# The x1 rows of the last phase loaded by GpSimd instead of SyncE

**Profiler page.** One profiled execution on the slowest core, in us unless ns is written; L12 is line 12 of the kernel. 1 busy time (PEld: TensorE's weight loads), 2 busy tenths in 40 slices (PEclk: granted clock), 3 DMA queues, 4 the chain that ended last, 5 costly groups with the idle time before them and its releaser, 6 DMA issues.

```text
span 792.7 us, 11159 instructions; the slowest of 8 cores (783.9 to 792.7 us)
## 1 busy us (share of the span) xinstructions
PE 634.4 (80%) x3767; PEld 339.8 (43%) x3767; DVE 292.3 (37%) x678; ACT 252.9 (32%) x443; POOL 142.0 (18%) x270
## 2 busy tenths in 40 slices
PE   0770525767888788889999999999999989999920
PEld 0750324635545555534444444444444433444410
DVE  3452468666788786300020020020020113454332
ACT  1040276466677766400020020020020113543332
POOL 1100000800000000067434442323233210000000
PEclk9995667889999999999999999999999998999975
DMA  7999423996336320369999998686699696999998
GB/s 192 182 150 152 116 106 133 174 248 175 136 107 227 121 113 9 134 93 156 162 209 156 127 184 105 77 172 80 85 267 188 99 226 175 308 284 308 290 299 332
DMA packets 60543, 135.91 MB, mean 171 GB/s; under 512 B 11876, under 2 KB 45094, under 8 KB 55334
## 3 DMA queue, kind: packets, MB, share of 16 engines
q0 software_dynamic: 42176, 42.48, 40.6%
q1 hardware_dynamic: 18312, 92.72, 36.4%
HBM read 131.49 MB, written 46.16 MB: 224 GB/s over the span
## 4 chain that ended last, share of the span: by engine, by line
PE 62%; DMA 16%; DVE 10%; issue 6%; ACT 3%; SPq 2%; DVEq 1%; POOL 0%; ACTq 0%; POOLq 0%
PE pffn L582 31%; DMA y<-x1r 8%; PE pff L519 7%; PE pffn L589 4%; PE pffn L608 4%; PE pconv L479 3%; DMA bias_scr<-blo 2%; DMA lbuf<-wk 2%; PE ptr L498 2%; DVE n2fm L744 2%; DVE ya L826 2%; DMA x1r<-x_scr 2%; ACT ya L982 1%; DMA gq<-gateq 1%; PE psq L415 1%
## 5 line engine op out<-in xcount | busy, mean ns | idle before, releaser
L582 PE MATMUL pffn<-lbuf,n2fm 128*128 128x512 bf16 x1120 | 242.5, 379 | 1.2 <-DVE fst L863 1.2
L377 POOL DMA_DIRECT2D lbuf<-wk x224 | 118.8, 582 | 479.6 <-PE pff L519 184.9
L582 PEld LDWEIGHTS pffn<-lbuf,n2fm 128*128 128x128 bf16 x1120 | 109.5, 98 | 133.6 <-issue 1.7
L883 DVE TENSOR_SCALAR_CACHE_REDUCE fst<-pffn 128x512 f32<-128x512 f32 x40 | 27.7, 692 | 258.5 <-PE pffn L593 258.1
L1010 ACT ACTIVATE fjunk<-fst 128x512 bf16<-128x512 f32 x40 | 25.2, 630 | 257.6 <-DVE fst L883 257.6
L608 PE MATMUL pffn<-lbuf,n2fm 128*128 128x512 bf16 x256 | 56.9, 380 | 4.5 <-DMA lbuf<-wk 4.5
L608 PE MATMUL pffn<-w,n2fm 128*128 128x512 bf16 x256 | 58.9, 390 | 0.0
L519 PE MATMUL pff<-lbuf,n2fm 128*128 128x512 bf16 x256 | 56.6, 379 | 1.1 <-DVE fst L863 1.1
L826 DVE SCALAR_TENSOR_TENSOR ya<-xb,ds,pconv 128x512 f32<-128x512 f32 x64 | 47.1, 737 | 19.5 <-PE pconv L479 13.3
L915 DVE TENSOR_TENSOR x1r<-fr,x1r 128x1024 f32<-128x1024 f32 x32 | 37.1, 1220 | 42.6 <-DMA x1r<-x_scr 36.7
L479 PE MATMUL pconv<-tb,n2fm 128*128 128x512 bf16 (+3 forms) x256 | 49.1, 317 | 0.1
(11 more groups left out here) (187 smaller groups left out, 607.5 us busy)
## 6 DMA issues: line engine op xcount, KB each, us to landing
lbuf<-wk POOLq DMA_DIRECT2D x224, 128.0 KB, 9.3
xb<-u SPq DMA_DIRECT2D x8, 2048.0 KB, 10.9
x_scr<-xb SPq DMA_DIRECT2D x8, 2048.0 KB, 7.5
x1r<-x_scr SPq DMA_DIRECT2D x8, 2048.0 KB, 12.1
y<-x1r SPq DMA_DIRECT2D x32, 512.0 KB, 13.4
f_scr<-fst SPq DMA_DIRECT2D x48, 256.0 KB, 7.2
fr<-f_scr SPq DMA_DIRECT2D x8, 1536.0 KB, 18.9
lbuf<-lora_a POOLq DMA_DIRECT2D x4, 1024.0 KB, 22.3
```

Source lines behind the costliest of these rows:

```text
L377: g.dma_start(out=lbuf[:, 512 * f:512 * f + 512], in_=wk[P * f:P * f + P, col0:col0 + 512]).then_inc(d_w[f], 16)
L582: i = t.matmul(out=pffn[t2][:, :], lhsT=fmcol(f, t2), rhs=lbuf[:, 512 * f:512 * f + 512], start=(f == 0), stop=False)
```

**Timings so far.**

| | before |
|---|---|
| median of 3 runs | 794.6 us (791.89 to 797.23) |
| the profiled execution: time / span of its slowest core | 794.23 us / 792.7 us |
| spans of the 8 cores | 783.9 to 792.7 us |
| TensorE (PE) busy | 634.4 us (80%) |
| VectorE (DVE) busy | 292.3 us (37%) |
| ScalarE (ACT) busy | 252.9 us (32%) |
| GpSimd (POOL) busy | 142.0 us (18%) |
| moved by DMA | 135.91 MB, mean 171 GB/s |
| 640 to 793 us alone | 42.72 MB, mean 279 GB/s |

**Task.**

```python
x = x + layernorm(s4_convolution(layernorm(x)))      # the result is called x1
x = x + layernorm(layernorm(x1) @ kernel + bias + lora(layernorm(x1)))   # here x is x1
# x: [1, 8192, 4096] float32; kernel: [4096, 4096] float32
```

**Modification.** The six loads of x1 for tiles 2 to 7, with the wait for the buffer's y stores ahead of each, move from the program of SyncE to the end of the program of GpSimd. They get semaphores of their own, and VectorE waits for these from tile 2 on.

```diff
+        d_x1late = [sem("d_x1late0"), sem("d_x1late1")]
...
                 if t2 + 2 < TT:
                     load_f(t2 + 2)
-                    s.wait_ge(d_yout[t2 % 2], 16 * NQ * (t2 // 2 + 1))
-                    s.dma_start(out=x1r[t2 % 2][:, :], in_=x1_scr[P * (t2 + 2):P * (t2 + 3), :]).then_inc(d_x1in[t2 % 2], 16)
...
+            for t2 in range(2, TT):
+                g.wait_ge(d_yout[t2 % 2], 16 * NQ * (t2 // 2))
+                g.dma_start(out=x1r[t2 % 2][:, :], in_=x1_scr[P * t2:P * (t2 + 1), :]).then_inc(d_x1late[t2 % 2], 16)
...
-                v.wait_ge(d_x1in[t2 % 2], 16 * (t2 // 2 + 1))
+                if t2 < 2:
+                    v.wait_ge(d_x1in[t2], 16)
+                else:
+                    v.wait_ge(d_x1late[t2 % 2], 16 * (t2 // 2))
```

**Estimate beforehand.** The prediction took the kernel to be bound by transfers where the change acts. From 794.6 us it took off 3.6 us for six dips and added 1 us at the end, giving 792.0 us, with a range of 780 to 801 us.

**Outcome.** About level: a run takes 0.48% less time than it did.

The changed kernel takes 792.32 us, the kernel before 796.39 us (medians of all 20 runs each); the ratio is 0.9952, with a 95% interval of 0.993 to 0.9974. That is 3.8 us at 794.6 us. (Runs in which one die ran at a lower clock are in these medians, but not in any ratio, interval or mean of cores' spans here.)

The account below looks back on a forecast made before the run.

Parts of the forecast that it names:

- That the phase is bound by transfers: Last phase: each tile moves 5.77 MB in about 18.3 us, 315 GB/s; TensorE is not the limit.
- What was lost is a dip at each handover: Last phase, six handovers: 190 to 223 GB/s in two microseconds against 301, costing 0.5 to 0.7 us each.
- SyncE's blockade: Last phase: SyncE stood 73.6 us in six waits ahead of x1 loads, unable to issue the next tile's stores.
- The term of 3.6 us: Six handovers of the last phase: the gain from removing their transfer dips, about 3.6 us.
- The term of 1 us at the end: Kernel's end: last x1 load shares engines with the next stores, leaving less to cover the last additions; costs 1 us.
- The sum: Whole kernel: 794.6 - 3.6 + 1 = 792.0 us.
- That the x1 loads come late: Last phase: loads beside stores arrive about 2 us later each over six tiles, giving 805 us; slower by over 1%: 0.15.
- That mixed loads and stores move more per microsecond: Last 110 us: some 10% more moved per microsecond, giving 784 us; faster by over 1%: 0.30.

**Why the prediction was right in size and wrong in cause.**

**The main cause.** With the x1 loads in a queue of their own, loads and stores move at once, and the eight cores move more bytes per microsecond in the steady part of the last phase, from 32 to 112 us after VectorE's first addition of x1: 314 and 318 GB/s in two profiles of the change, 298 and 296 in two of the kernel before. In the kernel before, loads moved alone in 54% of these microseconds (at 277 GB/s) and stores alone in 22% (at 315); in the change it was 5% and 1%, and both moved in 94%. What x1 now runs beside is stores: 81 GB/s of y moved while an x1 load did, 25 before. Two runs show that this is the queue and not the wait. With the x1 loads on GpSimd's queue and SyncE still waiting for the stores (75.6 us in six waits), the rate was 310 GB/s and the time 0.9967 (0.9941 to 0.9993) of that before. With everything in SyncE's one queue, in an order in which it doesn't wait ahead of the x1 loads, loads again moved alone in 54% of the time and the rate was 300 GB/s; the time was 1.0058 (1.0028 to 1.0089), which is no clean comparison, since that order is slower at the start and the end of the phase. With the loads on ScalarE's queue the rate was 315 GB/s and the time 0.9971 (0.9947 to 0.9995), so it needn't be GpSimd's. This accounts for at most half of the 3.8 us: the mean of the eight cores' spans fell by 1.5 and 1.9 us only, and the rest, a slowest core nearer to the others, stays open. Loads and stores interleaved in one queue were not tried; that both moved at 330 GB/s in the 24% of microseconds in which they met in the old queue speaks for the mixing rather than the number of queues, but doesn't show it.

**That the phase is bound by transfers: right.** TensorE does the same work in both (634.4 and 634.2 us busy), and in the steady part the DMA engines were busy for a share of 0.965 to 0.990 in every profile.

**The step that failed: "What was lost is a dip at each handover", put down to SyncE's blockade.** The dips were real: over all cores, the two microseconds after an x1 load is issued moved 193 and 190 GB/s before. But after the change they still moved only 247 and 254 GB/s, and with the x1 loads on their own queue and the wait kept 227 GB/s, so the wait made only a part of the dip. And the dips are the smaller part of what was lost: by these rates (an estimate), four of them, filled as far as they were, make up about a third of the bytes gained from 32 to 112 us. The other part is that stores issued behind an x1 load had to let it pass in the one queue. The x1 load itself did not start earlier in a queue of its own: its first packet started 3.3 and 3.1 us after the issue, 2.4 and 2.5 us before.

**The term of 3.6 us: too small.** At the measured rates 80 us of the old kernel's traffic take 80 x (1 - 298/314) = 4.1 us less, or 5.0 us with 318 GB/s. The six dips, taken as wholly filled in the forecast, gave some 6 x 2 x (247 - 193)/298 = 2.2 us of this kind; the mixing elsewhere gave the rest.

**The term of 1 us at the end: right in kind, too small.** From 112 us after the first addition to the last data the rate fell from 355 to 304 and 292 GB/s, as the y stores of tile 6 no longer wait behind the last x1 load and so no longer cover the last additions. What was left to move there, 5.06 and 4.45 MB per core, took 16.6 and 15.1 us; at 355 GB/s it would have taken 2.4 and 2.6 us less. With the last x1 load alone back in SyncE's stream, ahead of those stores, the rate there was 344 GB/s, the slowest core moved 384 and 413 GB/s up to its end, and the kernel took 791.03 us, 0.9936 (0.9912 to 0.996) of before; its lead over the change itself is within the intervals. Another 1.1 and 0.4 us went at the start (281 and 291 GB/s from 10 to 32 us, 296 before).

**The sum: right, and partly by luck.** Forecast were 2.6 us, measured 3.8 us. By the rates, the two profiles of the change gain 4.1 and 5.0 us and give 1.1 + 2.4 and 0.4 + 2.6 us back, which leaves 0.6 and 2.0 us: gain and price were both taken too small, and the errors cancel in part. The phase from the first addition to the end, a mean of 129.5 and 130.6 us per core before and 129.3 and 127.8 us after, is 1.5 us shorter on average. The mean of all cores' spans over many runs says the same: 787.6 us before (33 runs), 786.1 and 785.7 us after (17 and 10 runs). The slowest core, which the metric counts, gained more: 793.9 us before, 790.3 and 790.7 us after. So some 2 us of the measured gain are in no term of the sum. Why the cores lie closer together stays open; the slowest was 4.1 to 5.0 us above the mean in all five altered kernels, the one with a single queue included, and 6.2 and 6.3 us in the kernel before, so a second queue isn't needed for that.

**The rivals.** That the x1 loads come late did happen (14.5 us to landing, 12.1 before), but a tile's turn became shorter, not longer (from the x1 load of tile 3 to that of tile 7, four turns, a mean of 73.6 us per core, 76.3 before), so no 805 us. That mixed loads and stores move more per microsecond was named as the way to 784 us, with 10%; it was the cause of what happened, with 6% (316 against 297 GB/s), and much of it was given back.

**How two queues share the engines.** The Trainium skill, "DMA: Bandwidth & Descriptors", section "Queues, rings and completion order", says that each DMA engine takes turns between the queues that have work for it. The trace is in line with this: in the same 4 us the two queues moved 0.61 and 0.60 MB. By which rule they took turns no run here shows. The same page of the Trainium skill, section "Issuing engines are not separate DMA queues", says that issuing DMAs from several engines at once only saves the time that issuing takes. Here the measurement differs, and it decides: with SyncE's waits unchanged, the second queue alone raised the rate from 298 and 296 to 310 GB/s.

**What to carry to other kernels.**

When DMA engines are fully busy, look at what moves in each stretch, not only at the share: here loads alone moved 277 GB/s and stores alone 315, with the engines busy for a share of 0.92 and 1.03, and a second queue that mixed them brought the mean of the phase's steady part from about 297 to 316. Before a wait is blamed for a dip, put the wait back alone and take it out alone. And at the end of a kernel the order counts the other way: the load that the last work waits for should go first, with something left behind it to move.

**What the runs showed of the hardware that was not expected.**

- A DMA share near 1 is no rate. One queue without waits had a share of 0.990 and moved 300 GB/s; two queues had 0.978 and moved 314 and 318 GB/s.
- Loads alone differ too: f alone moved 243 GB/s and x1 alone 310 GB/s in the kernel before.
- A 4 KB packet of y took 214 and 218 ns on average in two profiles of the kernel before and 171 ns in both of the change; packets of f (648 and 658, then 700 and 684 ns) and of x1 (823 and 816, then 855 and 847 ns) took a little longer. The gain is in the stores' packets.
- Stores alone run at very different rates: on one core before, 155 packets, all of them below 8 KB, took the engines 3 us at 104.9% for 0.57 MB (190 GB/s), while up to the end, where y stores are most of what is left, the eight cores moved 395 GB/s. What slows the former wasn't isolated.
- GpSimd's queue and ScalarE's did the same for these 2 MB loads: 314 and 318 GB/s against 315 GB/s.
